# Moving the clamp of the tail's variance from VectorE to ScalarE in a fused state-space and feed-forward kernel

### What is the reference?

```python
x = x + ssm(_layernorm(x))              # convolution, silu, softplus, scan over the tokens
x = x + ffn(_layernorm(x))

def layer_norm(x, g, b):                # LN_EPS = 1e-05
    mu = jnp.mean(x, axis=-1, keepdims=True)
    var = jnp.mean(jnp.square(x - mu), axis=-1, keepdims=True)
    return (x - mu) * jax.lax.rsqrt(var + LN_EPS) * g + b

def ffn(x):
    h = layer_norm(x, ln1_g, ln1_b)
    h = gelu(h @ ternary_quant(w1).T + b1)
    h = layer_norm(h, ln2_g, ln2_b)     # the tail: its variance is what is clamped
    return h @ ternary_quant(w2).T + b2
```

### What was edited?

The clamp becomes a Relu on ScalarE that reads the variance from PSUM and writes `rstd_t`; the logarithm then works in place in `rstd_t` and takes epsilon as its bias. VectorE's clamp and its tile `var_t` go. The semaphore `s_clamp` is now raised by ScalarE.

```diff
             def tail_rstd(c):
                 act.wait_ge(s_clamp, c + 1)
-                wait(act, s_t1, c)
-                a.activation(wide(rstd_t, c), wide(var_t, c), ACT.Ln).then_inc(s_lnt, 1)
+                a.activation(wide(rstd_t, c), wide(rstd_t, c), ACT.Ln, bias=eps_f[:, 0:1]).then_inc(s_lnt, 1)
...
+            def clamp(c):
+                act.wait_ge(s_e2, c + 1)
+                wait(act, s_t1, c)
+                a.activation(wide(rstd_t, c), wide(side[1], c), ACT.Relu).then_inc(s_clamp, 1)
...
                 copy_C(s + 1)
                 if live(s - 2):
+                    clamp(s - 2)
                     tail_rstd(s - 2)
...
             decays(LAST, 3)
+            clamp(LAST - 2)
             tail_rstd(LAST - 2)
...
             back_rstd(LAST)
+            clamp(LAST - 1)
             tail_rstd(LAST - 1)
...
+            clamp(LAST)
             tail_rstd(LAST)
...
-            def clamp(c):
-                dve.wait_ge(s_e2, c + 1)
-                wait(dve, s_lnt, c)
-                v.tensor_scalar(wide(var_t, c), wide(side[1], c), 0.0, EPS, ALU.max, ALU.add).then_inc(s_clamp, 1)
...
                 scan(s, 0)
-                if live(s - 2):
-                    clamp(s - 2)
                 residual(s - 1)
...
             drive(LAST, 1)
-            clamp(LAST - 2)
             residual(LAST - 1)
...
             residual(LAST)
-            clamp(LAST - 1)
             tail_scale(LAST - 1)
-            clamp(LAST)
             tail_scale(LAST)
```

More of the change, by code:

```diff
@@ L135, in preln_ssm_ffn @@
         mean_sq = sb("mean_sq", [P, CHUNK])
-        var_t = sb("var_t", [P, CHUNK])
         rstd_t = sb("rstd_t", [P, CHUNK])
```

### Where does the old version spend its time?

One profiled execution on the slowest core, in us unless ns is written; L12 is line 12 of the kernel. 1 busy time (PEld: TensorE's weight loads), 2 busy tenths in 40 slices (PEclk: granted clock), 3 DMA queues, 4 the chain that ended last, 5 costly groups with the idle time before them and its releaser, 6 DMA issues.

```text
span 521.9 us, 6053 instructions
## 1 busy us (share of the span) xinstructions
PE 482.3 (92%) x1736; PEld 180.4 (35%) x1736; DVE 477.3 (91%) x231; ACT 467.9 (90%) x703; POOL 417.7 (80%) x191
## 2 busy tenths in 40 slices
PE   7867688999999999999999999999999998997985
PEld 5622323232333323233333333233333333231333
DVE  5599999999999999999999999999999999999811
ACT  6789799999999999999999999999999999787574
POOL 2368688796979989897979989897979888787842
PEclk9999899999999999999999999999999999897999
DMA  4386917446280836547390927447371818232000
GB/s 138 84 215 155 215 28 166 117 112 181 56 235 19 201 96 147 155 112 193 68 233 22 223 60 181 121 112 181 81 203 33 217 33 211 72 102 69 22 20 30
DMA packets 30527, 64.19 MB, mean 123 GB/s; under 512 B 6296, under 2 KB 8096, under 8 KB 30496
## 3 DMA queue, kind: packets, MB, share of 16 engines
q1 hardware_dynamic: 30304, 63.56, 48.4%
q10 hardware_dynamic: 192, 0.26, 0.2%
HBM read 9.27 MB, written 4.19 MB: 26 GB/s over the span
## 4 chain that ended last, share of the span: by engine, by line
DVE 63%; issue 25%; PE 6%; POOL 2%; SPq 2%; DMA 1%; ACT 1%; DVEq 1%; POOLq 0%; ACTq 0%
DVE state L703 38%; DVE driven L692 21%; DVE t L683 2%; SPq L196 1%; DVE x L672 1%; PE side L874 1%; PE side L893 1%; PE y_ps L846 1%; PE side L864 1%; DMA consts<-cols 1%; DVEq L58 1%; PE side L831 1%; POOL ob L338 0%; POOL ob L332 0%; DVE var_t L677 0%
## 5 line engine op out<-in xcount | busy, mean ns | idle before, releaser
L319 POOL TENSOR_TENSOR state<-state,C_rep 128x2048 f32<-128x2048 f32 (+1 forms) x68 | 291.6, 4288 | 64.9 <-DVE state L703 64.7
L703 DVE TENSOR_TENSOR_SCAN state<-decay,driven 128x2048 f32<-128x2048 f32 (+1 forms) x68 | 283.3, 4167 | 2.3 <-ACT decay L404 0.3
L404 ACT ACTIVATE decay<-rep,neg_a 128x510 f32<-128x510 f32 (+1 forms) x272 | 165.9, 685 | 0.0
L692 DVE SCALAR_TENSOR_TENSOR driven<-side,consts,rep 128x2048 f32<-128x2048 f32 (+1 forms) x68 | 151.7, 2231 | 11.6 <-DMA rep<-drive_in 5.5
L831 PE MATMUL side<-u,consts 128*128 128x512 f32 (+1 forms) x136 | 71.5, 608 | 6.2 <-ACT rstd_f L424 6.2
L846 PE MATMUL y_ps<-state,gather 128*32 128x512 f32 (+1 forms) x544 | 69.2, 582 | 2.7 <-POOL state L319 2.6
L864 PE MATMUL side<-x2r,w1c 128*128 128x512 f32 (+1 forms) x136 | 61.8, 591 | 6.5 <-DVE driven L692 4.1
L471 ACT ACTIVATE hid<-side,bias 128x512 f32<-128x512 f32 (+1 forms) x68 | 44.9, 662 | 16.9 <-PE side L864 15.3
L893 PE MATMUL side<-hid,w2c 128*128 128x512 f32 (+1 forms) x136 | 57.7, 567 | 0.0
L813 PE MATMUL side<-xr,conv_d 128*128 128x512 f32 (+1 forms) x102 | 45.2, 578 | 1.7 <-POOL xr L300 1.5
L831 PEld LDWEIGHTS side<-u,consts 128*128 128x128 f32 x136 | 23.8, 194 | 51.6 <-issue 27.8
(11 more groups left out here) (122 smaller groups left out, 597.0 us busy)
## 6 DMA issues: line engine op xcount, KB each, us to landing
rep<-drive_in SPq DMA_DIRECT2D x240, 128.0 KB, 2.4
C_rep<-c_sb SPq DMA_DIRECT2D x60, 256.0 KB, 4.7
xf<-xT SPq DMA_DIRECT2D x15, 256.0 KB, 3.5
xb<-xT SPq DMA_DIRECT2D x15, 256.0 KB, 3.9
outT<-ob SPq DMA_DIRECT2D x15, 256.0 KB, 2.7
rep<-drive_in SPq DMA_DIRECT2D x28, 64.0 KB, 2.0
C_rep<-c_sb SPq DMA_DIRECT2D x8, 128.0 KB, 2.8
consts<-cols SPq DMA_DIRECT2D x1, 512.0 KB, 3.7
```

What stands on the lines that cost most here:

```text
L319: g.tensor_tensor(h, h, wide(C_rep[:, c % 2, i], c).unsqueeze(1).broadcast_to([P, JS, width(c)]), ALU.mult).then_inc(s_gate, 1)
L404: last = a.activation(starts(groups(decay[:, n % DECAYS], c)[:, j]), starts(wide(rep[:, c % 2, j], c)), ACT.Exp, scale=neg_a[:, JS * i + j ...
L692: v.scalar_tensor_tensor(groups(driven, c), wide(side[SPREAD_BANK[i]], c).unsqueeze(1).broadcast_to([P, JS, width(c)]), col("bB")[:, i:i + ...
L703: v.tensor_tensor_scan(state[:, n % STATES, 0:size], decay[:, n % DECAYS, 0:size], driven[:, 0:size], 0.0, ALU.mult, ALU.add).then_inc(s_s ...
```

### How fast was the old version?

| | before |
|---|---|
| median of three runs | 524.31 us (523.02 to 525.6) |
| the profiled execution's own time, and its span | 523.73 us, 521.9 us |
| TensorE busy | 482.3 us (92%) |
| VectorE busy | 477.3 us (91%) |
| ScalarE busy | 467.9 us (90%) |
| GpSimd busy | 417.7 us (80%) |

### Faster or slower?

The edit cost 0.54% of the run time.

| | before | after |
|---|---|---|
| median of seven runs | 525.07 us (523.02 to 525.6) | 527.53 us (527.12 to 529.48) |
| ratio after to before | | 1.0054, 95% interval 1.0034 to 1.0074 |
| profiled execution's own time, and its span | 523.73 us, 521.9 us | 528.31 us, 526.4 us |
| TensorE busy | 482.3 us | 485.4 us |
| VectorE busy | 477.3 us | 470.1 us |

A forecast was written before the change was run, and what follows sets the result against it. After the change a TensorE-ScalarE loop, no longer VectorE, was to bound rounds: 6 us lost over some 12 rounds, less 1 us of decay lead and 0.6 us in each of two last rounds, net +3.7 us: 528.0 us (522.5 to 532.0).

The forecast's parts named there:

- The time and the direction: Whole kernel: 528.0 us, range 522.5 to 532.0; chances slower 0.55, same 0.33, faster 0.12.
- VectorE's saving: Steady rounds: without its 0.67 us clamp VectorE's own round falls from 29.14 to about 28.5 us; ScalarE needs about 29.2.
- The loop: TensorE's front-centering product to last GELU 13.54 us, to next logarithm 15.49 us; with Relu 29.7 us, or 29.5 us.
- What the Relu adds to ScalarE: ScalarE, each steady round: Relu reading 128x512 takes 0.62 us, counted as 0.65 us since the logarithm must wait.
- The loss: Steady stretch: about 0.5 us over a 29.14 us round, in some 12 rounds, 6 us.
- The lead of ScalarE's decays: First decay ends at 275.11, the scan reading it starts at 276.08: 1 us of lead is eaten first.
- The last rounds: Last two rounds: no new chunk enters, ScalarE has room, and VectorE saves 0.6 us in each.
- The net of 3.7 us: Whole kernel: the 6 us loss less what comes back, about +3.7 us, giving 528.0 us.

### Why was the prediction right, and where its terms were off?

The main cause of the 0.5% is that the PSUM bank of the tail's variance is released later. TensorE's next front-centering product writes that bank. VectorE's clamp used to free it at 251.94 us of the trace, before TensorE came to the product at 252.13; ScalarE's Relu stands behind the decays and the copy of C in program order, and TensorE now stands 0.46 us idle for it in each full round. What follows on TensorE up to the GELUs, and ScalarE's work from there to the next Relu, closes a loop of 29.54 us where a round was 29.14 us. A round is one chunk's turn in the steady stretch. With that late release put into the kernel before, so that TensorE waits for ScalarE's logarithm in place of the clamp, and nothing else, the rounds took 29.56 us and the kernel 529.55 us. With the Relu put one instruction earlier in the changed kernel, the same instructions took 29.13 us a round and 523.67 us. The Relu itself held ScalarE 0.14 us less there, a third of that gain at most. With the logarithm behind the Relu made 0.09 us shorter the round fell by 0.01 us only, so the work that ScalarE does between the Relu and the GELUs does not set it.

- *The time and the direction.* 528.0 us was forecast, within 522.5 to 532.0; 527.53 us was measured against 525.07 us before, ratio 1.0054 (1.0034 to 1.0074).
- *VectorE's saving is lost in the round.* The forecast was that VectorE, which set the pace, would need 28.5 us without its clamp, and that ScalarE and the loop would not let the round fall. That is right: its 0.67 us clamp went, and in its place VectorE waits 0.79 us a round for TensorE. Even with the Relu moved earlier the round was 29.13 us, with 0.17 us idle left on ScalarE. That ScalarE is then what sets it is argued from that small idle time, not tried.
- *The loop.* The forecast was 29.7 us, or 29.5 us if TensorE's small wait for its input goes. It went, and the loop is 29.54 us. Two of its terms were off, each way: from the product to the end of the last GELU it was 13.32 us where 13.54 us was put, and from the Relu's start to the product 0.73 us (0.58 us of Relu, 0.15 us to TensorE) where 0.65 us was put, which left out the 0.15 us.
- *What the Relu adds to ScalarE.* 0.65 us was forecast; 0.62 us from its start to the logarithm's, and 0.10 us more in the logarithm (0.72 us for 0.62 us), which now reads a bias tile. The second part was missed. It did no harm here: without the bias tile the kernel took 527.62 us. The Trainium skill says in "ScalarE: Activation LUTs", section "What ACT_TABLE_LOAD costs", that a per-partition pointer operand adds about 93 ns to an ACTIVATE. The trace agrees: the logarithm took 0.72 us with the bias tile and 0.63 us when it was left out.
- *The loss.* 6 us was forecast, 0.5 us in 12 rounds. It was 0.39 us in the ten rounds between VectorE's second and twelfth residual addition (one per round, counted from the first full chunk), 3.94 us. TensorE waited for the Relu in 12 rounds, but in the first and the last of them, which hold half chunks, the kernel still gained 0.38 and 0.14 us.
- *The lead of ScalarE's decays.* ScalarE's decays ended 1 us before the scan of VectorE that reads them, and this lead was forecast to be eaten before any round grew longer. The decay of the changed kernel ends at 278.64, the scan starts at 279.09: half a microsecond of it is still there, since the loop closes over TensorE first. So this term was too large.
- *The last rounds.* Forecast was that VectorE gets 0.6 us back in each of two. This step failed: from the twelfth residual addition to the last, the kernels differ by 0.03 us. VectorE does skip the clamps there, but ahead of the last full residual addition the clamp was not on the path: that addition starts 1.61 us after the end of the instruction ahead in the kernel before, with the clamp between two waits for TensorE (0.57 and 0.34 us), and 1.60 us after it in the changed kernel, all of it a wait for TensorE. Of the forecast 0.6 us the round before that one gave 0.14 us, and the last full round was 0.24 us longer than before; why it grew stays open.

The net of 3.7 us came out near the measured 2.5 us (3.2 us in the traces, start-up aside) because the loss was taken too large and so was what comes back. The slower round and its cause were foreseen; that these two errors nearly cancel was luck.

### What carries over to other kernels?

The shared bank was released when its reader's turn came in ScalarE's program order, not when its data were ready: the last product that writes the variance ended at 282.04 us, and the Relu started at 284.69. When a read of PSUM moves to another engine, compare the place where it then ends with the place where the next writer wants the bank, and add up the loop from that writer over the engines back to the reader. If the loop is the longest path, move the read forward in program order: here one instruction earlier gave the whole 0.4 us a round back. The Trainium skill's "Perfetto Trace Analysis", section "Optimization Strategy", advises to find what a gap waits for and to make that start sooner. The 0.46 us gap on TensorE, which went when the Relu was put one instruction earlier, bears it out.

### What was not expected of the hardware?

The start-up varies by more than the round costs, in instructions that are the same. In the kernel before, the first 512-wide front-centering product took 1.02 us; in the kernel before with nothing but TensorE's wait moved from the clamp to the logarithm, whose start-up is the same, it took 1.91 us, and so it did in the changed kernel, while the profile gives a granted clock of 1.00 for the first 10 us of all three. In the last rounds of the kernel before, the product that sums the GELUs' output took 1.94 us at a granted clock of 0.50 (1.2 GHz), where it took 1.07 us at 1.00, which is nearly the same ratio. So the lower level may be at work here too, though the profile does not print it; this stays open. The first residual addition on a full chunk started at 77.25 us, 79.72 us and 78.24 us in these three. Spans of single executions therefore can't tell a change of this size; the length of a round, which in the changed kernel repeats within 0.02 us, can.
